# Masks of ten score tiles per head moved from TensorE matmuls to VectorE minima, in a sparse-attention and FFN layer

### What is the reference?

```python
h = _layernorm(x, axis=-1) * (1 + ca) + sa          # x: 4 x 2048 x 2048
x = x + ga * attn(h)
h = _layernorm(x, axis=-1) * (1 + cb) + sb
x = x + gb * ffn(h)                                 # 2048 -> 2 x 8192 -> 2048
# attn: 16 heads of 128, key blocks of 64, 8 blocks kept, window 64
cmp_mask = idx[:, None] >= blk_end[None, :]
p_cmp = jax.nn.softmax(jnp.where(cmp_mask[None, None], s_cmp, -1e+30), axis=-1)
imp = p_cmp + 2.0 * cur_blk[None, None]
sel = jax.lax.top_k(imp, SEL)[1]
blk_sel = jax.nn.one_hot(sel, nb).sum(-2) > 0
slc_mask = blk_sel[..., idx // BS] & causal[None, None]
s_full = jnp.einsum('bnhd,bmhd->bhnm', q, k) * scale
p_slc = jax.nn.softmax(jnp.where(slc_mask, s_full, -1e+30), axis=-1)
swa_mask = causal & (idx[:, None] - idx[None, :] <= WIN)
p_swa = jax.nn.softmax(jnp.where(swa_mask[None, None], s_full, -1e+30), axis=-1)
o = o_cmp * g_cmp[..., None] + o_slc * g_slc[..., None] + o_swa * g_swa[..., None]
```

### What was edited?

A head has 18 slots: the four W slots are gone. In the ten slots that hold diagonal or previous blocks (`BAND`, 0 to 9) TensorE makes the bare scores only. After the exponential, VectorE takes minima with masks of 0 or 2^127: with the window mask into a tile `PW` of its own, with the triangle in place, and with the selection in place. The selection mask is spread to all partitions by `stream_shuffle` from `T_sb`, whose row layout has changed so that each group of 32 partitions holds it. The other eight slots keep their selection matmul. The transposed selection of the first head moves from ahead of the scores to slot 3. There are eight `P_sb` buffers where there were four; their new memory comes from two of the early loads of the output weights. Some modulation work moves to other slots and buffers.

```diff
 EPS = 1e-5
+KEEP = 2.0 ** 127
...
-    c["swam"] = np.concatenate([first, gen], 1).astype(BF)
-    c["tri"] = (KEYOFF * (tk > tq).astype(np.float32)).astype(BF)
+    c["swam"] = (KEEP * np.concatenate([first, gen], 1)).astype(BF)
+    c["tri"] = (KEEP * (tk <= tq).astype(np.float32)).astype(BF)
...
     for g in range(2):
-        for wi in range(2):
-            for a in range(2):
-                jl = 2 * wi + a
-                segs.append((4 * g + jl, jl * 128, 128, a * 256))
-                segs.append((8 + 4 * g + jl, jl * 128, 128, a * 256 + 128))
-            out.append(("W", g, segs))
-            out.append(("D", g, [(o + c0, 0, 512, 0)]))
+            out.append((g, [(o + c0, 0, 512, 0)]))
-            out.append(("D", g, [(o + c0 + 1, 128, 384, 0), (o + c0 + 3, 384, 128, 384)]))
-        out.append(("D", g, [(c0 + 2, 256, 256, 0), (8 + c0 + 2, 256, 256, 256)]))
+            out.append((g, [(o + c0 + 1, 128, 384, 0), (o + c0 + 3, 384, 128, 384)]))
+        out.append((g, [(c0 + 2, 256, 256, 0), (8 + c0 + 2, 256, 256, 256)]))
...
-PV_AT = {}
-for _p, _s in enumerate(SLOTS):
-    PV_AT.setdefault(_p + (3 if _s[0] == "W" else 2), []).append(_p)
+BAND = {5 * g + k: [(jl, a, 8 * a + jl) for jl, a in b]
+        for g in range(2) for k, b in enumerate([[(0, 0)], [(0, 1)], [(1, 0), (3, 0)],
+                                                 [(1, 1), (3, 1)], [(2, 0), (2, 1)]])}
+BSEQ = {p: k for k, p in enumerate(sorted(BAND))}
+PV_AT = {3: [("W", 0), ("W", 1)], 4: [("W", 2), ("W", 3)], 5: [("W", 4), ("D", 0), ("D", 1)],
+         6: [("D", 2), ("D", 3)], 7: [("D", 4)],
+         9: [("W", 5), ("W", 6)], 10: [("W", 7), ("W", 8), ("W", 9)],
+         11: [("D", 5), ("D", 6)], 12: [("D", 7), ("D", 8)], 13: [("D", 9), ("D", 10)],
+         14: [("D", 11), ("D", 12)], 15: [("D", 13)], 16: [("D", 14)], 17: [("D", 15)],
+         18: [("D", 16)], 19: [("D", 17)]}
...
+MASK_AT = {}
+for _p in range(10):
+    MASK_AT.setdefault((2, 3, 4, 4, 5, 6, 7, 8)[_p] if _p < 8 else _p, []).append(_p)
+MASK_FIRST = {5: [0], 6: [1, 2], 7: [3, 4], 8: [5, 6, 7, 8]}
+MASK_FIRST[9] = [9]
+NP, NM = 8, 4
...
-LATE_SLOTS = 6
+LATE_SLOTS = 5
...
+    at = {1 if h < H - 1 else LATE_SLOTS + 1: [("VC", h, 0)], 11: [("OT", h, 0)]}
+    if h == 0:
+        at[3] = [("T", 0, 0), ("T", 0, 1)] + at[3]
-        at[16] = [("SC", n, 0)]
-        at[20] = [("T", n, 0)]
-        at[21] = [("T", n, 1)]
+        at[14] = [("SC", n, 0)]
+        at[17] = [("T", n, 0), ("T", n, 1)]
...
-               ("SC", 0, 0), ("T", 0, 0), ("T", 0, 1)]
+               ("SC", 0, 0)]
...
-    P_sb = V_(B + 57472, [128, 4, 512], BF16)
+    P_sb = [V_(B + 57472 + 1024 * i if i < 4 else DD + 24576 + 1024 * i, [128, 512], BF16)
+            for i in range(NP)]
+    M_sb = V_(DD + 24576, [128, NM, 512], BF16)
+    M_32 = V_(DD + 24576, [128, NM, 256], F32)
+    T_32 = V_(B + 45184, [128, 2, OT // 2], F32)
...
+    PW = V_(SC0 + 10496, [128, 4, 2, 128], BF16)
...
-        for dc in range(4):
+        for dc in range(2):
             load_wo(dc)
         e.wait_ge(f_full, F_NO[("V", H - 1, 3)] + 1)
-        for dc in range(4, NDC):
+        for dc in range(2, NDC):
...
         def scores(h, p):
-            kind, g, segs = SLOTS[p]
-            gs = h * NSL + p
+            g, segs = SLOTS[p]
             if p == 0:
                 e.wait_ge(rope_done, 3 * h + 3)
-            if kind == "D":
-                e.wait_ge(f_evA, ACT_NO[("T", h, g)])
             bank_free(("S", h, p))
             sb = bank(F_BANK[("S", h, p)])
-            n = 0
-            for (c, q0, wd, c0) in segs:
+            for n, (c, q0, wd, c0) in enumerate(segs):
                 qs = slice(g * 512 + q0, g * 512 + q0 + wd)
                 mm = e.matmul(sb[:, c0:c0 + wd], K_sb[:, h % 2, c * 128:(c + 1) * 128],
-                              Q_sb[:, h % 2, qs], start=(n == 0), stop=(kind == "W" and n == 3))
-                n += 1
-            if kind == "D":
-                for (c, q0, wd, c0) in segs:
-                    qs = slice(g * 512 + q0, g * 512 + q0 + wd)
-                    diag = c < 8 and c >= 4 * g
-                    end = c0 + wd == 512
-                    mm = e.matmul(sb[:, c0:c0 + wd], eexp[:, c * 128:(c + 1) * 128],
-                                  T_sb[:, h % 2, qs], start=False, stop=end and not diag)
-                    if diag:
-                        mm = e.matmul(sb[:, c0:c0 + 128], ident, tri, start=False, stop=end)
+                              Q_sb[:, h % 2, qs], start=(n == 0),
+                              stop=(n == len(segs) - 1 and p in BAND))
+            if p not in BAND:
+                if p == len(BAND):
+                    e.wait_ge(f_evA, ACT_NO[("T", h, 1)])
+                c = segs[0][0]
+                mm = e.matmul(sb, eexp[:, c * 128:(c + 1) * 128],
+                              T_sb[:, h % 2, g * 512:(g + 1) * 512], start=False, stop=True)
             mm.then_inc(s_full, 1)
...
+        def pv_band(h, p):
+            g = SLOTS[p][0]
+            grp = 2 * h + g
+            e.wait_ge(pw_rdy, 10 * h + BSEQ[p] + 1)
+            if p == 0:
+                e.wait_ge(f_evV, DVE_NO[("V", h, 3 if h < H - 1 else 2)])
+                if h == 0:
+                    e.wait_ge(init_rdy, 9)
+            elif g == 1 and h == H - 1:
+                e.wait_ge(f_evV, DVE_NO[("V", h, 3)])
+            for jl, a, c in BAND[p]:
+
+                if a == 0 and grp >= 1:
+                    e.wait_ge(cmb, 4 * (grp - 1) + jl + 1)
+                mm = e.matmul(bank(jl)[:, 129:258], PW[:, jl, a, :],
+                              V_sb[:, h % 2, c + 4 * g, 0:129], start=(a == 0), stop=False)
+            mm.then_inc(pw_used, 1)
...
+            if p in BAND:
+                e.wait_ge(pm_rdy, 10 * h + BSEQ[p] + 1)
             else:
                 e.wait_ge(p_rdy, gs + 1)
...
             elif kind == "T":
-                e.activation(T_sb[:, n % 2, i * 512:(i + 1) * 512], src, AF.Copy
+
+                e.activation(T_sb[:, n % 2, i * 512:(i + 1) * 512], src, AF.Identity, scale=tsc
                              ).then_inc(f_evA, 1)
...
+                if gs >= NP:
+                    e.wait_ge(p_used, gs - NP + 1)
+                e.activation(P_sb[gs % NP], bank(F_BANK[("S", h, p)]), AF.Exp, scale=KAPPA
                              ).then_inc(p_rdy, 1)
...
-            e.tensor_tensor(Tin[:, :, 32:64], rank, thr.unsqueeze(2).broadcast_to([128, 8, 32]),
-                            ALU.is_lt).then_inc(tin_rdy, 1)
+            T4 = Tin.rearrange("p j (q r) -> p j q r", q=4)
+            for a in range(2):
+                ranks = rank.rearrange("p j (c a) -> p j a c", a=2)[:, :, a:a + 1, :]
+                e.tensor_tensor(T4[:, :, 2 * a:2 * a + 2, 0:16],
+                                ranks.broadcast_to([128, 8, 2, 16]),
+                                thr.unsqueeze(2).unsqueeze(3).broadcast_to([128, 8, 2, 16]),
...
+            e.tensor_tensor(T4[:, :, :, 24:32], rank.rearrange("p j (q r) -> p j q r", q=4),
+                            thr.unsqueeze(2).unsqueeze(3).broadcast_to([128, 8, 4, 8]),
+                            ALU.is_lt).then_inc(tin_rdy, 1)
+            e.tensor_tensor(T4[:, :, :, 16:24], pc.rearrange("p j (q r) -> p j q r", q=4),
+                            cmf.unsqueeze(2).unsqueeze(3).broadcast_to([128, 8, 4, 8]),
                             ALU.mult).then_inc(tin_rdy, 1)
...
+        def heads(P, p):
+            k = p % 5
+            if k < 2:
+                return P[:, 0:128]
+            return P.rearrange("p (s n) -> p s n", n=128)[:, 0:(3 if k == 4 else 4):(2 if k == 4 else 3), :]
+        def twice(tab):
+            return tab.unsqueeze(1).broadcast_to([128, 2, 128])
+        def band(h, p):
+            k, gs = p % 5, h * NSL + p
+            P = P_sb[gs % NP]
+            e.wait_ge(p_rdy, gs + 1)
+            nb = 10 * h + BSEQ[p]
+            if nb >= 5:
+                e.wait_ge(pw_used, nb - 4)
+            own, oth = swam[:, 1, 0:128], swam[:, 1, 128:256]
+            if k == 0:
+                e.tensor_tensor(PW[:, 0, 0, :], heads(P, p), own, ALU.min).then_inc(pw_rdy, 1)
+                e.tensor_tensor(heads(P, p), heads(P, p), tri, ALU.min).then_inc(tri_k, 1)
+            elif k == 1:
+                e.tensor_tensor(PW[:, 0, 1, :], heads(P, p), swam[:, 0, 128:256] if p == 1 else oth,
+                                ALU.min).then_inc(pw_rdy, 1)
+            elif k == 2:
+                e.tensor_tensor(PW[:, 1:4:2, 0, :], heads(P, p), twice(own), ALU.min
+                                ).then_inc(pw_rdy, 1)
+                e.tensor_tensor(heads(P, p), heads(P, p), twice(tri), ALU.min).then_inc(tri_k, 1)
+            elif k == 3:
+                e.tensor_tensor(PW[:, 1:4:2, 1, :], heads(P, p), twice(oth), ALU.min
+                                ).then_inc(pw_rdy, 1)
+            else:
+                e.tensor_tensor(PW[:, 2, :, :], heads(P, p),
```

(149 more changed lines are left out.)

24 lines of the change are left out of this document (3 added, 21 removed), and 5 rows, old and new, of the table PV_FIRST.

### What did one profiled run look like?

How to read it: one execution, slowest core, us unless ns; L and a number is a source line. 1 busy time by engine, 2 the same in 40 slices (tenths; PEclk the granted TensorE clock), 3 DMA queues, 4 the chain that set the end, 5 groups by cost and what they waited for, 6 DMA issues and landing times.

```text
span 2518.6 us, 43449 instructions; the slowest of 8 cores (2508.2 to 2518.6 us)
## 1 busy us (share of the span) xinstructions
PE 2381.6 (95%) x17616; PEld 1325.1 (53%) x17616; DVE 603.0 (24%) x1366; ACT 525.9 (21%) x888; POOL 138.0 (5%) x261
## 2 busy tenths in 40 slices
PE   2468999999999999999999999999999999999999
PEld 2345776676777666644444444444444444444444
DVE  5624333343433334326300000001100000000000
ACT  4402333333333343335200000000000000000000
POOL 1011000000001000100000000000000000000000
PEclk9978999999999999999999999999999999999999
DMA  9977445545444531492443444434343439545520
GB/s 232 237 137 126 82 88 94 101 85 105 90 86 87 109 75 48 97 232 87 84 84 70 82 75 76 81 70 84 69 82 71 80 73 172 122 102 122 114 66 34
DMA packets 60144, 252.57 MB, mean 100 GB/s; under 512 B 7728, under 2 KB 8240, under 8 KB 45616
## 3 DMA queue, kind: packets, MB, share of 16 engines
q0 software_dynamic: 37008, 184.76, 41.5%
q1 hardware_dynamic: 22944, 65.03, 7.9%
HBM read 405.15 MB, written 16.78 MB: 168 GB/s over the span
## 4 chain that ended last, share of the span: by engine, by line
PE 84%; DMA 9%; DVE 4%; issue 1%; ACT 1%; SPq 0%; DVEq 0%; ACTq 0%; POOL 0%; POOLq 0%
PE PS L928 35%; PE PS L944 18%; PE PS L627 10%; PE PS L641 7%; DMA ARENA<-ARENA 4%; PE PS L721 4%; DMA ARENA<-xtok 3%; PE PS L814 2%; PE PS L853 2%; PE PS L822 2%; DMA ARENA<-wmod 2%; PE PS L699 1%; DVE ARENA L1153 1%; PE PS L774 1%; DVE ARENA L1144 1%
## 5 line engine op out<-in xcount | busy, mean ns | idle before, releaser
L928 PE MATMUL PS<-ARENA 128*128 128x512 bf16 x4096 | 886.1, 379 | 3.5 <-DVE ARENA L1347 3.5
L928 PEld LDWEIGHTS PS<-ARENA 128*128 128x128 bf16 x4096 | 401.1, 98 | 488.3 <-issue 6.5
L944 PE MATMUL PS<-ARENA 128*128 128x512 bf16 x2048 | 442.2, 379 | 0.0
L627 PE MATMUL PS<-ARENA 128*128 128x512 bf16 x1440 | 345.7, 381 | 0.0
L944 PEld LDWEIGHTS PS<-ARENA 128*128 128x128 bf16 x2048 | 200.4, 98 | 241.6
L1022 ACT ACTIVATE ARENA<-PS 128x512 bf16<-128x512 f32 x352 | 210.5, 598 | 465.9 <-PE PS L822 310.2
L1347 DVE TENSOR_TENSOR ARENA<-ARENA,PS 128x512 bf16<-128x512 bf16 x128 | 87.9, 688 | 775.7 <-ACT ARENA L1072 775.7
L641 PE MATMUL PS<-ARENA 128*128 128x128 bf16 x4096 | 257.1, 220 | 0.0
L1072 ACT ACTIVATE ARENA<-PS 128x512 bf16<-128x512 f32 x128 | 76.4, 598 | 784.1 <-PE PS L928 783.7
L641 PEld LDWEIGHTS PS<-ARENA 128*128 128x128 bf16 x4096 | 238.3, 98 | 2.8 <-issue 0.6
L627 PEld LDWEIGHTS PS<-ARENA 128*128 128x128 bf16 x1440 | 132.9, 98 | 129.3 <-issue 3.1
(11 more groups left out here) (106 smaller groups left out, 1264.2 us busy)
## 6 DMA issues: line engine op xcount, KB each, us to landing
ARENA<-wu POOLq DMA_DIRECT2D x64, 1024.0 KB, 7.8
ARENA<-wmod POOLq DMA_DIRECT2D x96, 512.0 KB, 12.1
ARENA<-wl POOLq DMA_DIRECT2D x32, 1024.0 KB, 9.1
ARENA<-wqkv POOLq DMA_DIRECT2D x48, 512.0 KB, 9.6
ARENA<-xtok SPq DMA_DIRECT2D x16, 1024.0 KB, 18.0
ARENA<-ARENA SPq DMA_DIRECT2D x96, 128.0 KB, 3.2
ARENA<-wo POOLq DMA_DIRECT2D x16, 512.0 KB, 21.4
ARENA<-xoT SPq DMA_DIRECT2D x16, 512.0 KB, 12.6
```

Source lines behind the costliest of these rows:

```text
L627: mm = e.matmul(bank(F_BANK[t]), wqkv_sb[:, n % 2, part, dc, :], hT[:, dc, i * 512:(i + 1) * 512], start=(dc == 0), stop=(dc == NDC - 1))
L928: mm = e.matmul(bank(2 * ((k + 2) % 4) + proj), wu_sb[:, hc % 4, proj, dc, :], h2[:, hf, dc, :], start=(dc == 0), stop=(dc == NDC - 1))
L944: mm = e.matmul(bank((2 * dc + hf + 4) % 8), wl_sb[u % 8][:, hl, :], act_at(part * 32 + hl)[:, hf * 512:(hf + 1) * 512], start=(part == 0 ...
```

### How long did it take before?

| | |
|---|---|
| Median of 3 runs | 2659.17 us (2520.31 to 2884.97) |
| Profiled execution | 2520.1 us; span of its slowest core 2518.6 us |
| Granted TensorE clock, mean of each core | 0.986 to 0.99 of full speed |
| TensorE matmul busy | 2381.6 us, 95% of the span |
| VectorE, ScalarE, GpSimd busy | 603.0, 525.9, 138.0 us |

### What did the forecast say?

TensorE was taken to bound the attention part. 59 us removed plus 6.9 us once gave 66 us at most; less 10 us for order and output weights, 2520 - 56 = 2464 us. Range: all 66 us and a little more, to a loss of about half.

### Did it help?

Run time went up by 1.6%.

The kernel became slower, not faster. Against runs of the kernel before on the same chip the ratio is 1.0157, 95% interval [1.0115, 1.0198]. The profiled execution took 2556.0 us where the one before took 2520.1 us. The plain medians, 2560.68 and 2589.74 us, hold disturbed executions of both kernels; the ratio and the profiled executions leave them out.

A forecast was written before the change was run, and what follows sets the result against it.

The forecast's parts named there:

- What TensorE was relieved of: On TensorE, per head: 16 selection, 16 band score and 8 triangle matmuls removed, 3.7 us a head, 59 us for 16 heads.
- VectorE's volume: On VectorE, per head: shuffles and minima less 4 mask multiplications add 10 to 12 us, some 31 of 51.5 us in all.
- the rival in which the shuffles cost twice the estimate: VectorE limits each head; 3.5 us or more lost per head, 2525 or 2575 us; over 2% slower had chance 0.10.
- the loss by order: On VectorE, a minimum queued behind a rotary transfer delays values two or three slots later: 0.4 us a head taken off.
- The head start of 7 us: At the first scores, which no longer wait for the transposed selection: 6.9 us gained once.

### Why was the prediction wrong?

**The main cause.** TensorE asks VectorE for results a few slots after the scores, and between slots 5 and 9 of a head VectorE is 3 to 5 us behind: in the head read closely, slot 6's block was ready at 516.76 us and taken at 521.93, and the combination could have begun at 520.1 and began at 524.3. Most heads then have a wait of TensorE of about 3 us (42.7 us in all at the first value matmul of group 1, the second 512 queries, which needs the combination of group 0's outputs). Behind it TensorE runs at half clock for a few us: in the head read closely nearly 7 us, which cost another 3.4 us. Moving the places at which TensorE asks (window value matmuls from slots 9 and 10 to 11 and 12; one modulation tile, whose copy by VectorE the score of slot 11 waited for, from slot 9 to 15), with as many instructions of each kind on every engine, took the kernel (below: the variant with both requests later) from 2556.0 to 2485.3 us, ratio 0.9895 [0.9856, 0.9935] to the kernel before, where the change had 1.0157 [1.0115, 1.0198]. The transfers that VectorE stands at cannot explain it: it stood at them 66.9 us, to 69.6 us in the kernel after the change.

**What TensorE was relieved of: right, 3.3 us a head measured to 3.7 forecast.** 640 matmuls are gone, 40 a head. In heads with modulation work and at full granted clock, TensorE was busy 53.9 us before and 50.5 us in the variant with both requests later. Such a head took 53.7 to 56.0 us before and 52.1 to 53.1 us there, where 1.3 to 2.5 us of standstill a head are left.

**VectorE's volume: right, at the low end.** 10 to 12 us more a head were forecast, 31 of 51.5 us in all; the totals rose by 755.1 - 603.0 = 152 us, 9.5 us a head, and a stretch of 50 us in which TensorE hardly waited had 30.2 us of it. The shuffle took 438 ns for 256 four-byte elements and 225 ns for 64, so 213 ns per 192 elements, 1.1 ns each; the rival in which the shuffles cost twice the estimate and VectorE limits each head did not come about. The time that it named, 2525 to 2575 us, did, but by waits in a few slots and not by VectorE's volume. The Trainium skill, page "VectorE: DVE Perf Modes", section "The perf-mode tier table (the rule you actually need)", gives the shuffle one speed only, about 2400 ns for 2,048 elements, from which 1.2 ns each is an estimate; the trace, at 1.1 ns, is near it.

**The step that failed: the loss by order, put at 0.4 us a head, was over 5 us.** From slot 1 of head 1 to slot 6 of head 15 the kernel before took 772.6 us (268.23 to 1040.84) and the one after 800.0 us (272.21 to 1072.18). Fourteen heads at 3.7 us less should have given 721 us; 79 us are missing, 5.6 us a head (74 us, 5.3 a head, if the relief is taken as the 3.3 us measured). Two parts make them up. Over these heads TensorE stood still 61.8 us where it had stood still 15.4, so 46 us more. And it was busy 738.2 us for the matmuls that took 706.1 us in the variant with both requests later, so 32 us went into half clock. The prediction named the right mechanism, a minimum queued behind a rotary transfer, but gave its 0.4 us without a row or a working; it set VectorE's load against the length of a whole head. An average over a head says nothing of five slots in which the rotary step of the query and the first one of the keys (about 2.1 and 3.3 us), a combination (some 3 us) and the new masks all fall due. In the kernel before, VectorE stood still 297.0 us for these same transfers, and TensorE waited for little of what lay behind them (15.1 us for block sums, 5.3 us for the combination). That idle time looked like room, but now it lay in front of work that had become urgent.

**Half clock was not in the sum at all.** From 300 to 1060 us the mean granted clock was 0.96 in the kernel after, and 1.00 in the variant with both requests later. In the head read closely the clock fell from 2.4 to 1.2 GHz right behind a standstill of 3.08 us. The Trainium skill, page "TensorE: Matmul & The Clock Gate", section "What's actually happening", calls the lower clock the default, which activity lifts; the trace agrees as to the two levels (granted clock 0.50 and 1.00) and as to the fall behind a standstill.

**Moved transfers.** The modulation tiles went from slots 8 and 18 to 3 and 9; the prediction passed over this. Their weight loads now run beside the half-swaps of the rotary steps, transfers between parts of SBUF whose median time to land rose from 3.2 to 5.6 us, and VectorE stands at the query's. With the tiles at 8 and 15 it was 2.6 us and the kernel took 2527.1 us, 29 us less (one execution); 46 us of waits on VectorE stayed.

**Taking less of VectorE helps less.** Without any shuffles, which leaves the selection out of the band slots and takes 3.7 us a head off VectorE, the kernel took 2536.5 us (one execution). Taking the query's rotary step behind the combination only moved the wait to the last window block (45.1 us) and left the time as it was, 2556.1 us.

**The head start of 7 us.** The first scores did come some 11 us earlier (slot 1 of head 0 at 203.0 us, from 214.0), but in head 0 TensorE then met modulation weights that had not landed (5.6 us) and masks not yet made (4.4 us), with a few us at half clock behind each, and head 1 began 4 us later than before (272.2 against 268.2 us).

**What remains open.** With both requests later the kernel is still 21 us above the 2464 us that were forecast. Some 18 us of waits on the last window block and the start of head 0 are what its trace shows; they were not taken apart further.

### What carries over to other kernels?

When work moves from a full engine to a half-empty one, do not compare averages: write down, slot by slot, when each new result is made and when it is asked for, and include every wait for a transfer that stands ahead of it in the receiving engine's program. Idle time in front of a transfer is not room for work that someone waits for. Price a new wait of TensorE at about twice its length if it is as long as here (over 14 heads, against the variant with both requests later, 35.5 us more of standstill came with 32 us of half clock), and try a later request before taking work away: here it took no further buffer.

### What did the runs show of the hardware?

A standstill of TensorE of 3.08 us between stretches at 2.4 GHz was followed by nearly 7 us at 1.2 GHz, which cost 3.4 us. Three or so microseconds on a semaphore once a head were enough to bring the mean granted clock of the heads to 0.96, while in the variant with both requests later, where the waits were 2.1 us at most, it was 1.00. That is no safe length. In this same variant a wait of 2.07 us was followed by a granted clock of 0.71 over the next 3 us, though one of 1.92 us was not; with the modulation tiles at slots 8 and 15, five of six waits of 2.0 us were followed by 0.53 to 0.62 and one by 1.00. With the query's rotary step behind the combination, a wait of 2.84 us was followed by 1.00 at one place and by 0.54 at the next.

A 128 KB transfer between parts of SBUF took 4.4 to 5.9 us to land (medians) in the five kernels with a modulation tile in slot 3, and 2.6 and 3.2 us in the two that had it in slot 8.
